# A new order of the steps on four engines in a two-layer gated cross-attention and FFN kernel

**Profiler page.** The page is one execution under the profiler, slowest core; times in us unless marked ns, Lnnn a source line. Parts: engine busy times, 40 slices in busy tenths (PEclk is TensorE's granted clock), DMA queues, the critical chain, the costliest instruction groups (busy, mean ns, idle before and its releaser), DMA issues.

```text
span 222.5 us, 2969 instructions; the slowest of 8 cores (209.4 to 222.5 us)
## 1 busy us (share of the span) xinstructions
PE 180.5 (81%) x1132; PEld 151.7 (68%) x1132; DVE 151.5 (68%) x277; ACT 95.5 (43%) x169; POOL 55.5 (25%) x48
## 2 busy tenths in 40 slices
PE   0496389999999899999999980079999987888871
PEld 0375278888887689899999970079996975444430
DVE  0675069378889768687584730098967986999875
ACT  2660067531345335435434300244575537678430
POOL 1001024400304100423020020014003520887491
PEclk9999859999999999999999996559999999999998
DMA  5997979360203120234898999973200000020025
GB/s 118 299 320 208 248 241 306 123 269 1 94 3 115 75 81 25 94 99 133 121 230 179 275 129 195 245 179 101 94 3 0 0 3 0 1 94 0 4 95 189
DMA packets 12447, 27.77 MB, mean 125 GB/s; under 512 B 1680, under 2 KB 4752, under 8 KB 12432
## 3 DMA queue, kind: packets, MB, share of 16 engines
q1 hardware_dynamic: 9824, 24.43, 35.5%
q0 software_dynamic: 2608, 3.15, 10.5%
HBM read 28.62 MB, written 2.10 MB: 138 GB/s over the span
## 4 chain that ended last, share of the span: by engine, by line
PE 34%; DVE 24%; DMA 20%; ACT 7%; issue 6%; SPq 5%; POOL 2%; DVEq 0%; POOLq 0%; ACTq 0%
DMA w_raw<-in_w_chunks_dram 13%; DMA ii_bc<-in_inv_inter_dram 7%; DVE w_parts L742 6%; PE kg L563 6%; PE kg L564 6%; PE kg L565 6%; PE single L589 3%; PE double L571 3%; ACT w_parts L438 3%; DVE sm L912 3%; DVE stats L789 2%; SPq L304 2%; DVE xn L797 2%; DVE ffn_tiles L909 2%; DVE ffn_tiles L921 2%
## 5 line engine op out<-in xcount | busy, mean ns | idle before, releaser
L563 PE MATMUL kg<-kT_parts,w_parts 128*128 128x256 f32 x128 | 38.6, 302 | 13.7 <-DVE w_parts L742 13.7
L742 DVE TENSOR_TENSOR w_parts<-w_raw,w_parts 128x1024 fp32r<-128x1024 f32 x23 | 31.2, 1358 | 25.9 <-ACT w_parts L438 25.8
L356 POOL TENSOR_TENSOR rstd<-var_eps,minus_half 128x1 f32<-128x1 f32 x16 | 11.8, 739 | 122.6 <-DVE var_eps L792 97.2
L564 PE MATMUL kg<-kT_parts,w_parts 128*128 128x256 f32 x128 | 36.5, 285 | 0.0
L565 PE MATMUL kg<-kT_parts,w_parts 128*128 128x256 f32 x128 | 36.5, 285 | 0.0
L563 PEld LDWEIGHTS kg<-kT_parts,w_parts 128*128 128x128 f32 x128 | 24.8, 194 | 14.5 <-DVE w_parts L742 14.1
L563 PE MATMUL kg<-ctxT_parts,w_parts 128*128 128x512 f32 x64 | 27.3, 426 | 8.7 <-DVE ctxT_parts L753 8.7
L438 ACT ACTIVATE w_parts<-w_raw 128x1024 fp32r<-128x1024 f32 x23 | 24.3, 1057 | 16.8 <-DMA w_raw<-in_w_chunks_dram 16.8
L564 PE MATMUL kg<-ctxT_parts,w_parts 128*128 128x512 f32 x64 | 25.9, 404 | 0.0
L565 PE MATMUL kg<-ctxT_parts,w_parts 128*128 128x512 f32 x64 | 25.8, 402 | 0.0
L564 PEld LDWEIGHTS kg<-kT_parts,w_parts 128*128 128x128 f32 x128 | 24.8, 194 | 0.3
(11 more groups left out here) (151 smaller groups left out, 356.4 us busy)
## 6 DMA issues: line engine op xcount, KB each, us to landing
w_raw<-in_w_chunks_dram SPq DMA_DIRECT2D x23, 512.0 KB, 5.6
ctxT_raw<-in_ctx_T_dram SPq DMA_DIRECT2D x8, 256.0 KB, 8.3
xs<-in_x_dram SPq DMA_DIRECT2D x4, 512.0 KB, 9.8
ctx_raw<-in_ctx_dram SPq DMA_DIRECT2D x4, 512.0 KB, 9.5
out_dram<-xs SPq DMA_DIRECT2D x8, 256.0 KB, 2.0
wuT<-in_w_up_T_dram POOLq DMA_DIRECT2D x1, 1024.0 KB, 19.5
wdT<-in_w_down_T_dram POOLq DMA_DIRECT2D x1, 1024.0 KB, 32.5
ctx_raw<-in_w_gate_T_dram POOLq DMA_DIRECT2D x1, 1024.0 KB, 22.9
```

The lines of the kernel that those rows point to most:

```text
L356: nc.gpsimd.tensor_tensor(rstd[:, b, n:n + 1], var_eps[:, b, n:n + 1], minus_half[:, :], ALU.pow).then_inc(ln_rstd[n].sem, 1)
L563: nc.tensor.matmul(bank, w_hi[:, i % 2, k, :], of_hi, start=(k == 0), stop=False)
L564: nc.tensor.matmul(bank, w_hi[:, i % 2, k, :], of_lo, start=False, stop=False)
L742: nc.vector.tensor_tensor(w_lo[:, i % 2, :, :].rearrange("p k m -> p (k m)"), w_raw[:, i % RAW, :], w_hi[:, i % 2, :, :].rearrange("p k m ...
```

**Timings so far.**

| what | value |
|---|---|
| time, median of three runs | 221.45 us (220.21 to 232.05) |
| span of the profiled execution, slowest core (core 1) | 222.5 us |
| spans of the eight cores in it | 209.4 to 222.5 us |
| PE busy | 180.5 us (81%) |
| VectorE busy | 151.5 us (68%) |
| ScalarE, GpSimd busy | 95.5 us (43%), 55.5 us (25%) |
| moved by DMA | 27.77 MB, mean 125 GB/s |

**Task.**

```python
x = x + tanh(g_xattn[0]) * (softmax(ln(x) @ ctx^T) @ ctx)
y = ln(x); scores = 8 * softmax(y @ Wr^T + br)                 # 8 adapters of rank 16
x = x + tanh(g_ffn[0]) * 2 * einsum(y @ A^T, B, scores)
Q = ln(x) @ Wq^T + bq;  K = ctx @ Wk^T + bk                    # Wq, Wk 1024 x 1024
x = x + tanh(g_xattn[1]) * (softmax(Q @ K^T / sqrt(1024)) @ ctx)
y = ln(x).astype(bfloat16)                                     # quantised FFN, inner width 512
gate = quant_gemm(y * inv_gate, w_gate); up = quant_gemm(y * inv_up, w_up)
h = clip(silu(gate) * up, -10, 10).astype(bfloat16)
x = x + tanh(g_ffn[1]) * quant_gemm(h * inv_inter, w_down)
```

**Change tried.** Only the orders in `SCHEDULE` are rewritten; every step, load, buffer and wait is as before. In the early part ScalarE's `small.0` moves behind `turn1.0`, and `ctx.0` ahead of it. In the middle PE's `pv0.3`, `turn2.2`, `low.2` and `turn2.3` move from places between `project.85` and `project.106` to places behind `project.104` and `project.112`; `turn3.1`, `turn3.2` and `scores1.1` move from behind `project.146` to ahead of `project.139`. VectorE, ScalarE and GpSimd follow. At the end the order of `turn_u`, `turn_g`, `gate`, `up` and `down` differs in places.

```diff
--- before.py
+++ after.py
@@ -23,50 +23,50 @@
 
     "tensor": """
-project.0-2 project.8-11 project.3-5 project.12 project.6 turn1.0 project.7 project.13-14 scores0.0 project.15-22
-turn1.1 project.23-26 turn_probs0.0 project.27-29 pv0.0 scores0.1 project.30-31 turn_probs0.1 project.32-36 pv0.1
-project.37-38 turn2.0 project.39 low.0 project.40-41 turn2.1 project.42-46 low.1 turn_low.0 project.47-55 turn_low.1
-project.56-57 lora.0 project.58-61 turn1.2 project.62-63 lora.1 scores0.2 project.64-66 turn1.3 project.67 turn_probs0.2
-project.68-72 scores0.3 project.73-74 pv0.2 project.75-77 turn_probs0.3 project.78-85 pv0.3 project.86-95 turn2.2
-project.96-99 low.2 project.100-106 turn2.3 project.107-113 low.3 project.114-122 turn_low.2 turn_low.3 project.123-125
-turn3.0 project.126-127 lora.2 project.128 lora.3 scores1.0 project.129-133 turn_probs1.0 project.134-138 pv1.0
-project.139-146 turn3.1 project.147-156 scores1.1 project.157-159 turn3.2 project.160-168 turn_probs1.1 turn_u.0
-project.169-170 pv1.1 project.171-174 turn_g.0 project.175-177 gate.0 project.178-181 up.0 project.182-191 turn3.3
-scores1.2 scores1.3 turn_probs1.2 turn_u.1 turn_probs1.3 pv1.2 pv1.3 turn_inter.0 down.0 turn_g.1 gate.1 turn_u.2 up.1
-turn_g.2 gate.2 turn_u.3 up.2 turn_g.3 gate.3 up.3 turn_inter.1 down.1 turn_inter.2 down.2 turn_inter.3 down.3
+project.0-2 project.8-11 project.3-5 project.12 project.6-7 turn1.0 project.13 scores0.0 project.14-18 turn_probs0.0
+project.19-23 pv0.0 project.24-26 turn1.1 project.27 scores0.1 project.28-30 turn_probs0.1 project.31 turn2.0
+project.32-33 pv0.1 project.34-35 low.0 project.36-42 turn_low.0 project.43-48 lora.0 project.49-51 turn2.1 project.52
+low.1 project.53-58 turn1.2 project.59-60 turn_low.1 project.61-64 lora.1 project.65-70 scores0.2 project.71-76
+turn_probs0.2 project.77 turn1.3 pv0.2 project.78-79 scores0.3 project.80-87 turn_probs0.3 project.88-104 pv0.3
+project.105-112 turn2.2 project.113-114 low.2 turn2.3 project.115-121 low.3 turn_low.2 project.122-126 lora.2
+project.127 turn_low.3 project.128-130 turn3.0 project.131 turn3.1 project.132-133 scores1.0 lora.3 project.134
+turn_probs1.0 project.135-137 pv1.0 project.138 turn3.2 scores1.1 project.139-154 turn_probs1.1 project.155-160 pv1.1
+project.161-188 turn_u.0 turn3.3 turn_g.0 project.189-191 gate.0 up.0 scores1.2 scores1.3 turn_probs1.2 turn_probs1.3
+pv1.2 turn_inter.0 pv1.3 down.0 turn_u.1 turn_g.1 up.1 gate.1 turn_u.2 turn_g.2 gate.2 turn_u.3 up.2 turn_g.3 gate.3
+turn_inter.1 up.3 turn_inter.2 down.1 down.2 turn_inter.3 down.3
     "vector": """
-ctxT.0 ctxT.1 ctxT.2 weights.1 ctxT.3 ctxT.4 ctxT.5 ctxT.6 stats1.0 ctxT.7 norm1.0 small.0 project.7 weights.2 stats1.1
-project.15 norm1.1 scores0.0 weights.3 split_up.0 turn_probs0.0 project.23 weights.4 pv0.0 scores0.1 stats2.0
-turn_probs0.1 project.31 norm2.0 pv0.1 stats2.1 weights.5 norm2.1 stats1.2 norm1.2 project.39 low.0 route.0 weights.6
-stats1.3 low.1 project.47 weights.7 route.1 turn_low.0 project.55 lora.0 stats3.0 turn_low.1 weights.8 lora.1 norm1.3
-scores0.2 project.63 weights.9 turn_probs0.2 weights.10 scores0.3 pv0.2 turn_probs0.3 stats2.2 weights.11 pv0.3 norm2.2
-weights.12 stats2.3 weights.13 low.2 norm2.3 weights.14 route.2 norm3.0 stats3.1 weights.15 low.3 route.3 norm3.1
-turn_low.2 turn_low.3 weights.16 lora.2 weights.17 scores1.0 stats3.2 turn_probs1.0 lora.3 weights.18 stats3.3 pv1.0
...
+ctxT.0 ctxT.1 weights.1 ctxT.2 ctxT.3 ctxT.4 ctxT.5 ctxT.6 ctxT.7 stats1.0 norm1.0 weights.2 small.0 project.7
+scores0.0 stats1.1 project.15 turn_probs0.0 weights.3 project.23 norm1.1 pv0.0 stats2.0 scores0.1 norm2.0 weights.4
+turn_probs0.1 stats1.2 project.31 pv0.1 weights.5 low.0 stats2.1 route.0 split_up.0 norm2.1 weights.6 project.39
+turn_low.0 norm1.2 lora.0 project.47 stats1.3 low.1 weights.7 weights.8 route.1 project.55 turn_low.1 stats3.0 norm1.3
+project.63 weights.9 scores0.2 lora.1 turn_probs0.2 stats3.1 weights.10 pv0.2 scores0.3 weights.11 stats2.2 weights.12
+norm2.2 weights.13 turn_probs0.3 weights.14 pv0.3 stats2.3 weights.15 norm2.3 norm3.0 norm3.1 low.2 route.2 turn_low.2
+low.3 weights.16 route.3 lora.2 turn_low.3 stats3.2 weights.17 scores1.0 norm3.2 turn_probs1.0 lora.3 pv1.0 stats3.3
+stats4.0 weights.18 var4.0 norm3.3 scores1.1 weights.19 norm4.0 weights.20 turn_probs1.1 codes.0 weights.21 scale_u.0
+weights.22 pv1.1 weights.23 stats4.1 scale_g.0 var4.1 norm4.1 codes.1 scale_u.1 gate.0 scale_g.1 silu.0 scores1.2
...
     "scalar": """
-ctxT.0 ctxT.1 ctxT.2 weights.1 ctxT.3 ctxT.4 ctxT.5 ctxT.6 ctxT.7 small.0 turn1.0 project.7 weights.2 ctx.0 project.15
-split_up.0 weights.3 scores0.0 ctx.1 turn1.1 project.23 weights.4 turn_probs0.0 scores0.1 project.31 weights.5
-turn_probs0.1 turn2.0 turn2.1 project.39 weights.6 low.0 turn_low.0 project.47 low.1 weights.7 ctx.2 turn_low.1
...
+ctxT.0 ctxT.1 ctxT.2 weights.1 ctxT.3 ctxT.4 ctxT.5 ctxT.6 ctxT.7 ctx.0 project.7 weights.2 turn1.0 small.0 scores0.0
+project.15 weights.3 turn_probs0.0 ctx.1 project.23 turn1.1 scores0.1 weights.4 split_up.0 turn_probs0.1 ctx.2
+project.31 weights.5 turn2.0 low.0 project.39 weights.6 turn_low.0 project.47 ctx.3 weights.7 turn2.1 low.1 weights.8
...
     "gpsimd": """
-stats1.0 ctx.0 stats1.1 ctx.1 stats2.0 stats2.1 stats1.2 stats1.3 ctx.2 stats3.0 ctx.3 stats2.2 stats2.3 project.68
-stats3.1 stats3.2 project.84 stats3.3 var4.0 codes.0 var4.1 gate.0 codes.1 silu.0 var4.2 codes.2 var4.3 down.0 codes.3
-gate.1 gate.2 silu.1 silu.2 gate.3 silu.3 down.1 down.2 down.3
+stats1.0 ctx.0 ctx.1 stats1.1 stats2.0 stats1.2 ctx.2 stats2.1 stats1.3 stats2.2 ctx.3 stats3.0 stats2.3 project.68
+stats3.1 project.84 stats3.2 stats3.3 var4.0 codes.0 var4.1 codes.1 gate.0 silu.0 var4.2 var4.3 codes.2 down.0 codes.3
+gate.1 gate.2 silu.1 silu.2 gate.3 silu.3 down.1 down.2
```

More of the change, by code:

```diff
@@ L42 @@
-stats1.3 low.1 project.47 weights.7 route.1 turn_low.0 project.55 lora.0 stats3.0 turn_low.1 weights.8 lora.1 norm1.3
-scores0.2 project.63 weights.9 turn_probs0.2 weights.10 scores0.3 pv0.2 turn_probs0.3 stats2.2 weights.11 pv0.3 norm2.2
-weights.12 stats2.3 weights.13 low.2 norm2.3 weights.14 route.2 norm3.0 stats3.1 weights.15 low.3 route.3 norm3.1
-turn_low.2 turn_low.3 weights.16 lora.2 weights.17 scores1.0 stats3.2 turn_probs1.0 lora.3 weights.18 stats3.3 pv1.0
-stats4.0 weights.19 norm3.2 var4.0 norm4.0 weights.20 codes.0 scale_u.0 scores1.1 weights.21 scale_g.0 turn_probs1.1
@@ L47 @@
-weights.22 pv1.1 stats4.1 weights.23 var4.1 gate.0 norm4.1 codes.1 norm3.3 scale_u.1 silu.0 scale_g.1 scores1.2
-scale_i.0 scores1.3 turn_probs1.2 turn_probs1.3 pv1.2 stats4.2 pv1.3 var4.2 stats4.3 norm4.2 codes.2 var4.3 scale_u.2
-down.0 scale_g.2 norm4.3 codes.3 scale_u.3 gate.1 scale_g.3 gate.2 silu.1 silu.2 scale_i.1 gate.3 scale_i.2 silu.3
+ctxT.0 ctxT.1 weights.1 ctxT.2 ctxT.3 ctxT.4 ctxT.5 ctxT.6 ctxT.7 stats1.0 norm1.0 weights.2 small.0 project.7
+scores0.0 stats1.1 project.15 turn_probs0.0 weights.3 project.23 norm1.1 pv0.0 stats2.0 scores0.1 norm2.0 weights.4
@@ L50 @@
+stats4.0 weights.18 var4.0 norm3.3 scores1.1 weights.19 norm4.0 weights.20 turn_probs1.1 codes.0 weights.21 scale_u.0
+weights.22 pv1.1 weights.23 stats4.1 scale_g.0 var4.1 norm4.1 codes.1 scale_u.1 gate.0 scale_g.1 silu.0 scores1.2
+scores1.3 turn_probs1.2 scale_i.0 turn_probs1.3 pv1.2 stats4.2 pv1.3 var4.2 stats4.3 down.0 var4.3 norm4.2 codes.2
+scale_u.2 scale_g.2 norm4.3 gate.1 codes.3 scale_u.3 scale_g.3 gate.2 silu.1 silu.2 scale_i.1 gate.3 scale_i.2 silu.3
 down.1 scale_i.3 down.2 down.3
@@ L52 @@
     "scalar": """
-ctxT.0 ctxT.1 ctxT.2 weights.1 ctxT.3 ctxT.4 ctxT.5 ctxT.6 ctxT.7 small.0 turn1.0 project.7 weights.2 ctx.0 project.15
-split_up.0 weights.3 scores0.0 ctx.1 turn1.1 project.23 weights.4 turn_probs0.0 scores0.1 project.31 weights.5
-turn_probs0.1 turn2.0 turn2.1 project.39 weights.6 low.0 turn_low.0 project.47 low.1 weights.7 ctx.2 turn_low.1
-project.55 weights.8 turn1.2 project.63 scores0.2 weights.9 turn1.3 turn_probs0.2 project.71 ctx.3 weights.10 scores0.3
-turn_probs0.3 project.79 weights.11 project.87 weights.12 turn2.2 project.95 weights.13 project.103 low.2 weights.14
@@ L58 @@
[L58 to L62, removed]
@@ L63 @@
-scale_u.3 gate.1 turn_u.3 scale_g.3 gate.2 turn_g.3 scale_i.1 gate.3 turn_inter.1 scale_i.2 turn_inter.2 scale_i.3
+ctxT.0 ctxT.1 ctxT.2 weights.1 ctxT.3 ctxT.4 ctxT.5 ctxT.6 ctxT.7 ctx.0 project.7 weights.2 turn1.0 small.0 scores0.0
+project.15 weights.3 turn_probs0.0 ctx.1 project.23 turn1.1 scores0.1 weights.4 split_up.0 turn_probs0.1 ctx.2
+project.31 weights.5 turn2.0 low.0 project.39 weights.6 turn_low.0 project.47 ctx.3 weights.7 turn2.1 low.1 weights.8
+project.55 turn_low.1 turn1.2 weights.9 project.63 scores0.2 turn_probs0.2 project.71 turn1.3 weights.10 weights.11
@@ new lines @@
+project.79 scores0.3 project.87 weights.12 project.95 weights.13 turn_probs0.3 weights.14 project.103 weights.15
```

(6 more changed lines are left out.)

**Forecast.** The prediction took PE to carry the middle, full except at two large rests for data, and VectorE to hold the last 54 us. 221.5 less 4 (start) less 5 (middle) gives 212.5 us, range 206 to 219.

**Outcome.** Run time went down by 4.8%.

The new order takes 209.74 us (median of three runs, 209.08 to 211.92), where the kernel before took 221.45: the ratio is 0.952, with a 95% interval of 0.942 to 0.962. In the profiled executions the slowest core went from 222.5 to 207.9 us, and the eight cores, 209.4 to 222.5 us before, now lie between 205.6 and 207.9. The work is the same: PE is busy for 180.9 us, where it was 180.5. (One step name is gone from GpSimd's order, `down.3`; it holds no instruction.) Some executions of any of these kernels come out some per cent longer at a lower granted clock; the times given are medians of all, the ratios and intervals leave those out, and without them the kernel before takes about 220.8 us.

A forecast was written before the change was run, and what follows sets the result against it.

The forecast's parts named there:

- the two mechanisms that were priced for the middle: At PE's rest for chunk 18: issuing its load 3.6 us earlier, and moving about 3.6 us of steps into the rest.
- The middle term: PE's rest of over 12 us for chunk 18: 7 us if the load keeps its length, taken as 4 to 5.
- The earlier issue: Two turns and one low product leave the place ahead of chunk 18's load, so it can be issued 3.6 us earlier.
- The moved steps: Those steps, two more turns and one score product, about 3.6 us together, go into PE's rest for chunk 18.
- The cut: In the middle, GpSimd's three weight loads start together with the broadcasts, without head start, and may take 3.6 us back.
- The start: First scores near 24 us wait 4.5 us for ScalarE's copy; putting its small-gates step behind the copy brings 4 us.
- What was kept back: At the start, only 4 us taken, not all, since VectorE still waits for the load before finishing chunk 0.
- The end: Last 54 us, held by VectorE, busy for 46.16; its operations stay, so nothing was counted for the new order.

**Why the prediction came out right, and where its steps did not.**

The forecast was 212.5 us in a range of 206 to 219, and the time is 209.7. The place and the direction were right, and so were the two mechanisms that were priced for the middle. One effect had the wrong sign, one term was left at nothing, and the reason given for the start was too simple.

**The main cause.** The gain comes from the rest in the middle, where all engines stood for 11 us and PE for 13.4 until weight chunk 18 had landed; in the old kernel every core ends 79.0 to 79.6 us after that landing. GpSimd started its loads of the FFN weights there at 104.3 us, 6.9 us ahead of SyncE's five scale broadcasts and of chunk 18 behind them, and chunk 18 took 28.4 us. In the new order SyncE's loads come 8.4 us sooner, and GpSimd's, which wait by way of `stats2.3` for the later `pv0.3`, 2.7 us later: GpSimd's start 4.2 us behind the first broadcast, and chunk 18 takes 16.0 us and is issued 8.4 us earlier, so it lands at 122.7 and not at 143.5 us. The old kernel with nothing but GpSimd's first two loads moved behind the broadcasts took 210.2 us (0.952 of the time before, 0.944 to 0.959), as much gain as the whole rewrite; with those loads moved so far ahead that they were over in time it took 208.6 us. The new kernel with those loads put ahead of the broadcasts again took 214.2 (0.964): with chunk 18 as slow as before, the rest of the new order still brings over half of the gain. The two overlap, so neither has a share of its own that can be added to the other's.

**The middle term.** It was forecast as 3.6 us from an earlier issue of chunk 18, because two turns and a low product leave the place ahead of it, and 3.6 us from steps moved into the rest, 7 us, cut to 4 to 5 because GpSimd's loads, having lost their head start, would slow chunk 18. The earlier issue is there but smaller than forecast: PE goes from the end of chunk 7 to that of chunk 13 in 27.7 us and not in 30.1, 2.4 us less, with a new rest of 1.4 us in between. The issue itself came 8.4 us earlier, since PE was already 5.0 us ahead at chunk 7. The moved steps cover too: in the new kernel with GpSimd's loads ahead again and chunk 18 as slow as 30.3 us, PE's longest wait was 6.0 us and not 13.4. The cut had the wrong sign. It counted the loads as a group that starts together and asked when the group ends; what mattered was what chunk 18 found queued ahead of it. The lost head start took 12.4 us from its way to landing.

**The start.** The forecast took 4 us for ScalarE's step of the small gates, which stood ahead of the first copies and waited for a broadcast, with something kept back since VectorE still waits for the same load. What was kept back was too little. With ScalarE's step alone moved in the old kernel, the time stayed where it was (ratio 1.003, 0.995 to 1.010): PE's wait of 4.5 us for the copies became one of 3.3 us for the split of chunk 2, which still stood behind the load on ScalarE and VectorE. The start of the new order does more than that step. On its slowest core PE ends chunk 7 at 76.5 us and not at 81.5, and over the eight cores at 74.6 to 76.6 us and not at 74.7 to 82.6, so the cores no longer spread with the landing of that load. The forecast's size is near this, for a reason that by itself brought nothing. The low clock belongs to the wait: the first scores took 3.78 us at 0.50 of the clock, right behind the rest, and 1.95 us in the run with ScalarE's step moved, where no rest stood ahead of them.

**The end.** It was counted as nothing, since VectorE's operations stay. It costs 3.2 us: the new kernel with the old order from `scores1.2` on took 206.5 us, and the intervals of the two ratios lie apart (0.928 to 0.938 and 0.942 to 0.962). The same operations in another order keep VectorE waiting, 7.4 us busy in a stretch of 10 where the old end has it busy for 9.1, and on five of eight cores PE's granted clock fell after a rest of 2.0 us. By the cores where it fell and where it did not, the order is some 2 us of it and the clock 1.3.

**The sum as measured.** In one order of steps: from 220.8 us, GpSimd's loads behind the broadcasts are worth 10.6 (210.2). The rest of the new order without its end is worth 3.7 more (206.5), and the new end gives 3.2 back (209.7). In the other order the rest of the rewrite comes first and is worth some 7 us with the load still slow (213 to 214), and the load 3 to 4 more. The forecast added 4 and 5 us and came near the true 11. That it came so near is partly luck: it missed a gain (the load that got shorter) and a loss (the end), and they offset each other.

The Trainium skill, page "DMA: Bandwidth & Descriptors", section "Issuing engines are not separate DMA queues", says that copies started by ScalarE, SyncE or GpSimd all end on the same 16 DMA engines and interleave there. The traces agree. With GpSimd's loads ahead, the five broadcasts on the slowest core took 13.0 to 26.4 us; with those loads behind them, 7.6 to 14.3; with those loads long over, 7.4 to 12.5. And the load of the up weights took 23.2 us behind the broadcasts, 19.5 ahead of them and 14.1 in the quiet stretch.

**What to carry to other kernels.**

When a kernel stands still for a load, look at what every other engine has under way on the same DMA engines, and order the loads across queues by when they are needed: here the FFN weights, first used at 167 us, were ahead of a chunk that PE was ready for at 132.5. A load that is needed late goes either behind the urgent ones or so early that it has landed before them; both were worth the whole gain, by moving one step on the least busy engine. Behind them it can come too late itself: the gate weights then landed at 153.4 us, and PE waited 0.9 us for them. When a wait for a load is taken off one engine, look for every other step that waits for the same load: here the wait came back 3.3 of 4.5 us long. And a rewrite that moves everything at once should be undone part by part, since its end cost 3.2 us of what its middle had won.

**What was not expected of the hardware.**

Which set of loads stood ahead, a matter of some us, changed the time of a small load by over 12 us. With GpSimd's loads issued 6.9 us ahead, a 512 KB chunk queued behind 2 MB of broadcasts took 28.4 us on the slowest core (21.0 to 28.4 over the eight); with them issued 4.2 us behind the first broadcast, 16.0 (10.6 to 16.6); with them out of the way, 13.0 (9.8 to 14.0). The whole of the traffic took about as long as before: in the kernel before the loads from the up weights to the gate weights ran from 104.3 to 151.2 us, and in the new one the loads from the first broadcast to the gate weights ran from 102.8 to 147.1. The sets differ by a chunk or two, so this is a comparison by eye.

After its long rest PE came back at half its granted clock, 0.50 from 136 to 148 us, on the slowest core of the kernel before. That cost nothing at the end. From the split of chunk 18 to the end this core took 77.9 us, and the eight cores of the kernel with GpSimd's loads in the quiet stretch, whose clock there stays at 1.00 on the slowest core, took 77.7 to 78.0. VectorE and the loads hold that part. In the new kernel PE's longest rest in the middle is 1.4 us and the clock stays at 1.00, but on core 3 it falls again to 0.50 at 186 to 188 us, after the 2.0 us rest in the new end, and there, by the comparison of cores, it costs 1.3 us.

```profile
186.00:188.00 2.00, 2.00 (x6) 0.73 (x5) 1.93 (x4) 1.43 (x3) 1.64 (x2) 0.50 0.00 0
```

Core 4 of the same execution had the same rest of 2.0 us and kept its clock at 1.00, so the rest alone does not decide it; what does was not found.
